# Delta-rule attention on Trainium2: one joint 128x128 product a level for two chunks, with steps split by batch and a new order of issue

### What does this kernel compute?

```python
q = x @ Wq + bq
k = kr / jnp.maximum(jnp.linalg.norm(kr, axis=-1, keepdims=True), 1e-12)   # kr = x @ Wk + bk
v = x @ Wv + bv
def step(S, inp):
    q_t, k_t, v_t, a_t, b_t, g_t = inp
    Sk = jnp.einsum('bij,bj->bi', S, k_t)
    S_new = a * (S - b * (Sk[:, :, None] * k_t[:, None, :])) + b * (v_t[:, :, None] * k_t[:, None, :])
    o = jnp.einsum('bi,bij->bj', q_t, S_new) * g_t
    return (S_new, o)
_, outs = jax.lax.scan(step, S0, seq)          # seq: 256 tokens
return jnp.swapaxes(outs, 0, 1) @ Wo + bo
```

### Which lines change?

The rows of the second chunk are put in reversed order of their 16-row blocks (the host reorders `x`, and reorders the result back), so that its inverse has its new blocks below the diagonal where the first chunk has them above. `W` is the sum of both chunks' U, and one product a level serves both chunks; this is done for all three levels (`LEVELS = 3`), and the 64x64 products of the last one are gone. M then holds half of each chunk. Views with reversed blocks (`turned`) are read by several products, three of which are split in two, and the transposed blocks go to DRAM in four transfers per unit in place of one. GpSimd gets one addition a batch for W. Nearly every step now takes one batch (`u, p`), or one half of a batch, in place of a unit's two, with a place of its own in the order; all places are new. The table loads of ScalarE, the negated betas and the aggregation of the statistics became steps of their own.

```diff
-        def schedule(steps):
-            order = sorted((at + PERIOD * u, at, u) for at in steps for u in range(UNITS))
-            for _, at, u in order:
-                steps[at](u)
+            for name, step in steps.items():
+                for u in range(UNITS):
+                    if isinstance(AT[name], tuple):
+                        order += [(at + PERIOD * u, at, u, part, step) for part, at in enumerate(AT[name])]
...
-        LEVELS = 2
+        LEVELS = 3
...
+        def turned(ap):
+            return ap.rearrange("p (b r) -> p b r", r=BLK)[:, ::-1, :]
...
+        def alternate(pair, w, late):
+            return bass.AP(pair.tensor, pair.offset + (P if late else 0),
+                           [pair.ap[0], [2 * w, P // 2 // w], [w - P if late else P + w, 2], [1, w]])
...
             def half_product(n):
-                        for j, c in ((0, slice(0, P)), (1, slice(T, T + P))):
-                            last = pe.matmul(h[p][:, j * P:(j + 1) * P], U[s][:, c], M[u % R2][:, 2 * p + j, :],
-                                             start=True, stop=True)
-                        last.then_inc(s_Zp[n], 1)
+                    pe.matmul(h[p][:, 2 * P:3 * P], W[p][:, :], M[u % R2][:, p, :], start=True,
+                              stop=True).then_inc(s_Zp[n], 1)
...
             def off_diagonal(n):
-                        for j in range(NT):
-                            last = pe.matmul(h[p][:, (2 + j) * P:(3 + j) * P], Z[p][:, j, :], N[u % R2][:, 2 * p + j, :],
-                                             start=True, stop=True)
-                        last.then_inc(s_Np[n], 1)
+                    pe.matmul(h[p][:, 3 * P:4 * P], Z[p][:, :], alternate(inverses(u, p), w, True), start=True,
+                              stop=True).then_inc(s_Np[n], 1)
...
-            def half_product_last(u):
-                        last = pe.matmul(h[p][64:P, j * 64:(j + 1) * 64], U[s][0:64, j * T + 64:j * T + P],
-                                         M[u % R2][0:64, 2 * p + j, 0:64], start=True, stop=True)
-            def off_diagonal_last(u):
-                        last = pe.matmul(h[p][0:64, 256 + j * 64:256 + (j + 1) * 64], Z[p][64:P, j, 0:64],
-                                         N[u % R2][64:P, 2 * p + j, 64:P], start=True, stop=True)
...
             def gram(u, p):
-                    pe.matmul(f0[p][:, 0:T], kT[p][:, 0:P], kT[p][:, :], start=True, stop=True)
-                    pe.matmul(f0[p][:, T:T + P], kT[p][:, P:T], kT[p][:, P:T], start=True, stop=True).then_inc(s_G, 1)
+                pe.matmul(f0[p][:, 0:P], kT[p][:, 0:P], kT[p][:, 0:P], start=True, stop=True)
+                pe.matmul(f0[p][:, P:T], kT[p][:, 0:P], turned(kT[p][:, P:T]), start=True, stop=True)
+                pe.matmul(f0[p][:, T:T + P], kT[p][:, P:T], turned(kT[p][:, P:T]), start=True,
+                          stop=True).then_inc(s_G, 1)
...
             def values_queries(u, p):
-                    pe.matmul(f1[p][:, T:2 * T], vT[s][:, 0:P], qT[s][:, :], start=True, stop=True).then_inc(s_B0p, 1)
+                pe.matmul(f1[p][:, T:T + P], vT[s][:, 0:P], qT[s][:, 0:P], start=True, stop=True)
+                pe.matmul(f1[p][:, T + P:2 * T], vT[s][:, 0:P], turned(qT[s][:, P:T]), start=True,
+                          stop=True).then_inc(s_B0p, 1)
...
             def read_out(u, p):
-                    pe.matmul(h[p][:, 0:T], kn[s][:, 0, :], Pm[p][:, 0:T], start=True, stop=False)
-                    pe.matmul(h[p][:, P:T], kn[s][:, 1, :], Pm[p][:, T:T + P], start=False,
+                pe.matmul(h[p][:, 0:P], kn[s][:, 0, :], Pm[p][:, 0:P], start=True, stop=True)
+                pe.matmul(h[p][:, P:T], kn[s][:, 0, :], turned(Pm[p][:, P:T]), start=True, stop=False)
+                pe.matmul(h[p][:, P:T], kn[s][:, 1, :], turned(Pm[p][:, T:T + P]), start=False,
...
+            def joined_decays(u, p):
+                pool.tensor_tensor(straight(W[p][:, :]), turned(U[s][:, P:T]), turned(U[s][:, T:T + P]), ALU.add
+                                   ).then_inc(s_W, 1)
...
             def Z_out(n):
-                        act.copy(Z[p][:, :, :], h[p][:, 0:2 * P]).then_inc(s_Z[n], 1)
+                    act.copy(Z[p][:, :], h[p][:, 2 * P:3 * P]).then_inc(s_Z[n], 1)
...
             def joined(n):
                         dve.copy_predicated(
-                            columns(N[u % R2][:, 2 * p:2 * p + 2, :].rearrange("p j c -> p (j c)"), w, 1),
-                            columns(h[p][:, 2 * P:4 * P], w, 1)).then_inc(s_N[n], 1)
+                        alternate(inverses(u, p), w, True),
+                        h[p][:, 3 * P:4 * P].rearrange("p (i j c) -> p i j c", j=2, c=w)).then_inc(s_N[n], 1)
...
             def inverse_out(u):
-                for dram, src in ((N_dram, Xb), (M_dram, XbT)):
-                    sp.dma_start(diagonal(dram), src[:, :, :]).then_inc(s_Xo, 16)
+                sp.dma_start(diagonal(N_dram), Xb[:, :, :]).then_inc(s_Xo, 16)
+                for p in range(CH):
+                    for t in range(NT):
+                        at = (NT * p + t) * NB + t
+                        sp.dma_start(early_diagonal(M_dram, p, t), XbT[at:at + NB - 1:2, :, :]).then_inc(s_XTo, 16)
```

More of the change, by code:

```diff
@@ L240, in phase_attention @@
         s_X = sem("inverse_blocks")
[L241 to L246, removed]
+        s_W = sem("W")
+        s_Zp = [sem(f"Z_product{n}") for n in range(LEVELS)]
+        s_Z = [sem(f"Z{n}") for n in range(LEVELS)]
+        s_Np = [sem(f"N_product{n}") for n in range(LEVELS)]
+        s_N = [sem(f"N{n}") for n in range(LEVELS)]
+        s_NT = [sem(f"N_turned{n}") for n in range(LEVELS - 1)]
+        s_M = [sem(f"M{n}") for n in range(LEVELS - 1)]
         s_A0p = sem("A0_product")
@@ L325, in load_weights @@
                         sp.dma_start(dst, w.partition_broadcast(P)).then_inc(s_lw, 16)
[L327 to L358, removed]
+            def load_x(u, p):
+                b = CH * u + p
+                if u >= RX:
+                    sp.wait_ge(s_xn, NT * (b - CH * RX + 1))
+                    if own(b - CH * RX):
+                        sp.wait_ge(s_x2o[slot(b, RX)], 16)
+                sp.dma_start(x[slot(b, RX)][:, :, :], rows(A["x"], b)).then_inc(s_x[slot(b, RX)], 16)
@@ L360, in blocks_in, with U_out @@
+            def U_out(u, p):
+                b = CH * u + p
+                sp.wait_ge(s_U, NT * (b + 1))
+                if u and p == 0:
+                    sp.wait_ge(s_Gi, 32 * u)
+                sp.dma_start(turned_rows(U_dram, p),
+                             U[slot(b, R2)][:, P:3 * P].rearrange("p (a c) -> p a c", a=NT)
+                             ).then_inc(s_Uo, 16)
             def blocks_in(u):
@@ L393, in first_of_next, with store @@
                 sp.dma_start(K.cx[0:LASTV, KT - 1, :], own_ctx[(KT - 1) * P:OWN * V, :]).then_inc(K.s_cx, 16)
-            def store(u):
-                if u == UNITS - 1:
+            def store(u, p):
+                b = CH * u + p
+                if u == UNITS - 1 and p == 0:
                     first_of_next()
[L398 to L403, removed]
@@ L405, in _ @@
-            load_x(0)
-            load_xT(0)
-            sp.wait_ge(s_w, 16 * WEIGHTS)
-            load_x(1)
-            load_xT(1)
-            load_ctx(0)
+                if own(b):
+                    sp.wait_ge(s_x2, NT * (b + 1))
+                    sp.dma_start(rows(x2, b), x[slot(b, RX)][:, :, :]).then_inc(s_x2o[slot(b, RX)], 16)
+                sp.wait_ge(s_xn, NT * (b + 1))
+                sp.dma_start(rows(xn3, b), xno[slot(b, R2)][:, :, :]).then_inc(s_out[slot(b, R2)], 16)
+            for p in range(CH):
+                load_x(0, p)
@@ L411, in _ @@
+            for p in range(CH):
+                load_xT(0, p)
+            sp.wait_ge(s_w, 16 * WEIGHTS)
+            for p in range(CH):
+                load_x(1, p)
+            for p in range(CH):
+                load_xT(1, p)
+            for p in range(CH):
+                load_ctx(0, p)
             for u in range(2, FIRST_LOADS):
-                load_x(u)
+                for p in range(CH):
+                    load_x(u, p)
             sp.wait_ge(s_c, CONSTS)
-            for dram in (N_dram, M_dram):
-                for j in range(2 * CH):
+            for dram, many in ((N_dram, 2 * CH), (M_dram, CH)):
+                for j in range(many):
@@ L622, in keys_out, with key_squares @@
-            def keys_out(u):
-                for b, p in batches(u):
-                    act.wait_ge(s_ktr, b + 1)
-                    act.copy(kT[p][:, :], f0[p][:, 0:T]).then_inc(s_kT, 1)
-            def queries_out(u):
+            def key_squares(u, p):
+                b = CH * u + p
+                act.wait_ge(s_kab, b + 1)
+                if u:
+                    act.wait_ge(s_kn, NT * CH * u)
+                for t in range(NT):
+                    act.activation(sq[p][:, t, :], kab[p][:, t, 0:C], ACT.Square,
```

(185 more changed lines are left out.)

779 lines of the change are left out of this document (341 added, 438 removed), and 30 rows, old and new, of the table AT.

### What did one profiled run look like?

One profiled execution on the slowest core, in us unless ns is written; L12 is line 12 of the kernel. 1 busy time (PEld: TensorE's weight loads), 2 busy tenths in 40 slices (PEclk: granted clock), 3 DMA queues, 4 the chain that ended last, 5 costly groups with the idle time before them and its releaser, 6 DMA issues. The chain is left out here.

```text
span 1723.9 us, 31512 instructions; the slowest of 8 cores (1718.5 to 1723.9 us)
## 1 busy us (share of the span) xinstructions
PE 1540.3 (89%) x10024; PEld 1195.0 (69%) x10024; DVE 1220.2 (71%) x3426; ACT 949.1 (55%) x2442; POOL 802.4 (47%) x1677
## 2 busy tenths in 40 slices
PE   6699999999999999999999969999967878886686
PEld 5588888888888888888888854444445656664575
DVE  4366777777777767676666456999967887773696
ACT  2355556565555556565555538889943544553342
POOL 3556465565656465565646325798621111210122
PEclk9899999999999999999999979999977998998698
DMA  5335343423323232323322127322210031000110
GB/s 144 83 105 144 108 128 93 116 76 90 98 74 101 85 101 80 106 77 86 101 74 76 51 90 203 97 82 74 61 49 25 7 91 56 7 19 13 37 49 31
DMA packets 223390, 137.52 MB, mean 80 GB/s; under 512 B 76162, under 2 KB 220714, under 8 KB 223226
## 3 DMA queue, kind: packets, MB, share of 16 engines
q1 hardware_dynamic: 221562, 134.66, 27.5%
q10 hardware_dynamic: 1664, 0.86, 0.2%
HBM read 93.85 MB, written 41.63 MB: 79 GB/s over the span
## 5 line engine op out<-in xcount | busy, mean ns | idle before, releaser
L1023 PE MATMUL a_f<-a_xT,a_Wqgv 128*128 128x256 f32 x768 | 178.9, 383 | 0.1
L465 POOL TENSOR_TENSOR a_rstd<-a_mv,a_lneps 128x4 f32<-128x4 f32 x96 | 19.3, 201 | 311.0 <-DVE a_mv L766 310.3
L1023 PEld LDWEIGHTS a_f<-a_xT,a_Wqgv 128*128 128x128 f32 x768 | 141.1, 190 | 23.0 <-issue 6.3
L758 DVE BATCH_NORM_STATS2 a_stats<-a_x 128x6 f32<-128x256 f32 x384 | 134.1, 411 | 8.5 <-DMA a_x<-in_x 8.5
L504 POOL TENSOR_TENSOR a_Xb<-a_Xb,a_outer 32x14 f32<-32x14 f32 (+6 forms) x448 | 114.2, 255 | 35.1
L500 POOL TENSOR_TENSOR a_outer<-a_Xb,a_Gb 32x14 f32<-32x14 f32 (+6 forms) x448 | 112.2, 251 | 35.3
L1503 PE MATMUL b_g<-b_xT,k_wg 128*128 128x512 bf16 (+1 forms) x384 | 115.8, 383 | 14.0 <-DVE b_h L1456 13.1
L1456 DVE SCALAR_TENSOR_TENSOR b_h<-b_u,b_su,b_si 128x512 f32<-128x512 f32 (+1 forms) x128 | 92.8, 740 | 32.5 <-ACT b_si L1406 20.4
L1443 DVE TENSOR_REDUCE b_parts<-b_h 128x1 f32<-128x1024 f32 x96 | 115.7, 1207 | 0.0
L1503 PE MATMUL b_u<-b_xT,k_wu 128*128 128x512 bf16 (+1 forms) x384 | 115.1, 381 | 0.0
L706 ACT COPY a_x1T<-a_g 128x512 f32<-128x512 f32 x64 | 37.5, 586 | 125.8 <-PE a_g L1169 125.8
(11 more groups left out here) (370 smaller groups left out, 4300.9 us busy)
## 6 DMA issues: line engine op xcount, KB each, us to landing
a_x<-in_x SPq DMA_DIRECT2D x64, 256.0 KB, 3.9
a_xT<-in_xT SPq DMA_DIRECT2D x64, 256.0 KB, 4.3
xn_scratch<-a_xno SPq DMA_DIRECT2D x64, 256.0 KB, 2.2
b_x<-xn_scratch SPq DMA_DIRECT2D x21, 512.0 KB, 4.0
a_U_rows<-a_U SPq DMA_DIRECT2D x64, 128.0 KB, 1.8
a_N<-a_N_rows SPq DMA_DIRECT2D x32, 256.0 KB, 2.8
a_M<-a_M_rows SPq DMA_DIRECT2D x32, 256.0 KB, 3.3
h_scratch<-b_h SPq DMA_DIRECT2D x8, 768.0 KB, 6.9
```

The costliest lines, as they stand in the source:

```text
L758: dve.bn_stats(stats[n][p][:, t, :], x[s][:, t, :]).then_inc(s_st[n], 1)
L1023: last = pe.matmul(bank[:, at:at + T], Wqgv[:, m, k, :], xT[s][:, k, :], start=k == 0, stop=k == ND - 1)
```

### How fast was the old version?

| | us |
|---|---|
| median of 3 runs | 1729.44 |
| lowest, highest | 1726.88, 1740.67 |
| the profiled execution's own time | 1725.67 |
| its span in the trace (slowest core) | 1723.9 |
| spans of the eight cores | 1718.5 to 1723.9 |

### What was expected?

TensorE was taken to bound the attention stage. Removed products (1.40 us a batch) less splits (0.03 to 0.8), reordering zero, gave 1.0 us times 64 batches, 64 us: likeliest 1665 us, range 1640 to 1706.

### What happened to the run time?

The edit saved 4.6% of the run time.

| | before | after |
|---|---|---|
| median, us | 1735.06 (4 runs, 1726.88 to 1740.91) | 1655.12 (4 runs, 1651.19 to 1659.65) |
| ratio | | 0.9543, 95% interval 0.9487 to 0.9599 |
| profiled execution, us | 1725.67 | 1656.53 |
| its span in the trace, us | 1723.9 | 1654.4 |
| spans of the cores, us | 1718.5 to 1723.9 | 1630.4 to 1654.4 |

What follows compares the result with a forecast made beforehand.

Steps and rivals of the forecast that it cites:

- TensorE bounds the stage, and work taken off it counts: Attention stage: TensorE busy 296.36 of each 300 us, so removed work shortens it almost one for one while its queue stays filled.
- Splitting and reordering counted as zero: Attention stage: splitting steps by batch adds few semaphore waits and gives in-order queues finer grain; size zero.
- The sum, net 0.6 to 1.37 us a batch, taken as 1.0: TensorE in the attention stage: removed products less split costs, 1.0 us a batch times 64 batches, 64 us.
- The removed products: Level products on TensorE: six full ones replace eight full and four 64x64 ones, saving 1.40 us a batch.
- The three splits: Gram, value-query and readout products: each 256-column product becomes two of 128, giving back 0.03 to 0.8 us a batch.
- the forecast 64 us: Whole kernel: total saving expected from TensorE's work in the attention stage, 1.0 us times 64 batches.
- VectorE's third copy costs nothing: VectorE gets a third predicated copy; with no engine but TensorE near full, it should cost nothing.
- The slower side: TensorE's queue head behind unfinished work: 3.5 us waits in 32 units, a loss of 48, 1777 us; slower chance 0.08.

### Why the time fell, and where the prediction was right and wrong

The main cause: the joint products take 1.05 us a batch off TensorE, which sets the pace of the stage, and the staggered order (each batch's part of a step at a place of its own) puts other products into the time in which a batch waits for its copies, so that the saving shortens the stage. Neither did it alone. With the removed products put back into the new kernel, it ran at 0.9929 of the time before, with the joint products in two versions of the old coarse order (both batches of a unit side by side) at 1.0036 and, in one execution, 1.0145, and with both changes at 0.9543. Put at the new places but with both batches of a step together again, the kernel was back at 0.9929: 67 of the 79 us hang on the staggering. A coarse order tuned for the joint products was not tried, so what the best one would reach is not shown.

**TensorE bounds the stage, and work taken off it counts (right, under a condition that was only half said).** The prediction had the saving shorten the stage almost one for one, as long as TensorE's queue stays filled. Putting the removed work back cost 67 us, so in the new kernel nearly every microsecond of TensorE's work is paid. In the kernel before it was less so: it was listed as busy for 98.8% of the time, yet four transposes between two levels took 0.81 us from start to start where four cost 0.43 us unhindered. The Trainium skill has the reason on its page "Perfetto Trace Analysis", section "Tensor Engine Instruction (MATMUL, LD_WEIGHTS)": the start of a TensorE record is a real event, its end is estimated from the instruction's size. The traces agree, in that a product is listed with 0.39 us where the next one starts 0.22 us later, and that a hop (from one step of the levels on TensorE to the next) with 0.44 us of work shows at most 0.17 us of idle time in 0.8 us. The same page, under "Identifying the Most-Contended Engine", warns against reading headroom from the busy share of products; here the share was 98.8% in the kernel before, with those waits in it, and 98.0% in the new kernel, which has 8% less work a unit (2.39 of 29.71 us). In the coarse orders with the joint products it did fall, to 92%.

**Splitting and reordering counted as zero (wrong; this step failed).** The prediction held that splitting the steps by batch "adds few semaphore waits and gives the in-order queues finer grain; I count it as zero". The runs show that most of the gain hangs on it. A level is a chain of hops from TensorE through ScalarE or VectorE and back. In the coarse order the two batches pass through a hop together. With the joint products a hop there took 0.74 to 0.88 us with 0.44 us of TensorE's work in it; with twice that work, in the kernel before, the product hops of the second level had taken 1.07 and 1.11 us, and those of the last level, with its smaller products, 0.79 and 0.80. So only part of the removed work shortened a hop, and waits elsewhere took the rest: TensorE was busy for 92% of the time, and the kernel was no faster than before. With the parts together at the new places TensorE idled for 35.5 us in 500, of which 13.0 stood between two levels and the rest in the attention and the readout. The staggered order puts other products, such as 0.87 us of the value projection, between a batch's hops.

**The sum, net 0.6 to 1.37 us a batch, taken as 1.0 (right in sign, one term mis-sized).** The removed products were priced at 1.40 us a batch from the busy times of their groups; start-to-start times give 1.24, and putting them back cost 67/64 = 1.05 us (about 0.23 us for a full product and 0.15 for a 64x64 one, which had been read as 0.20 in hops that held a wait). The three splits (a 256-column product made into two of 128 columns, for the reversed blocks) were priced at 0.03 to 0.8 us from the same busy times. They cost 0.005 us each by their starts, and taking all three back changed nothing that could be measured (0.9556 against 0.9543, with intervals of 0.009 and 0.006 either way). The upper bound came from reading a group's busy time as its cost; groups that stand alone are listed with the overlapping end of each record. So the forecast 64 us came near the 67 that the work is worth because two errors offset each other (the products priced too high, the splits too), and the order's own 12 us (0.9929 with the old work) make up the measured 79. That it came so near was luck.

**VectorE's third copy costs nothing (right here, not in general).** The last level's result is now copied by VectorE, where ScalarE did it. In the new kernel it doesn't hold TensorE up noticeably. With the joint products in the coarse order it stood behind 2.03 us of normalisation and 1.27 us of scaling, and TensorE waited 24.4 us for it in 500 us. After some of these waits, in 7 of 16 units, TensorE's granted clock was at half for 3 to 4 us, which cost an estimated 20 us or more over the stage. Moving the copy ahead moved the wait to another product (22.4 us), so it was no cause by itself; the 19 us that this gained are about what the clock gave back.

**The slower side (not met, but its mechanism is real).** The prediction named a head of TensorE's queue behind unfinished work as the way to lose. That is what the joint products did at the old places, where TensorE idled for 1.4 to 1.5 us a unit at one product; the prediction had put 3.5 us.

**What the new kernel does not get.** On core 3 a unit fell by 2.76 us, 2.39 for the work and 0.37 for the order, 85.5 us over the stage. The slowest core of the profile got less, for its clock was lower early in the stage (below). That the same happens in the timed executions was not shown; their cores lie 18 to 24 us apart.

### What carries over to other kernels?

In a software pipeline with in-order queues, price an instruction by the starts of its neighbours, not by its listed length, and measure each hop between engines beside the work that lies in it: where the hop is longer than the work, removing work gives less than its price until other work is put there. A change that removes work and a change that staggers the parts of a step should be judged together; here each alone moved the time by under 1.5%, both by 4.6%. When a moved instruction ends a wait, look where the wait went before counting it as gained.

### What did the runs show of the hardware?

**Small products are dear.** Four records of 64x64 (two float32 products) took 0.37 us from start to start in the kernel with the work put back, 0.185 us a product, where a 128x128 product took 0.22 us:

```profile
512.25 0.44 PE L1162 MATMUL a_h<-a_M,a_W 64*64 64x64 f32 x4
512.62 0.49 PE L1165 MATMUL a_h<-a_M,a_W 128*128 128x128 f32 x2
512.95 0.39 PE L1166 MATMUL a_h<-a_M,a_W 128*128 128x128 f32 x2
```

The full product right behind them took 0.33 us. By the run with only these put back a 64x64 product cost 0.15 us. The Trainium skill, page "FP8 and Floating Point Precision", section "TensorE Precision Notes", has true float32 as four passes through the array. Four passes of 128 columns at 2.4 GHz are an estimated 0.213 us, with which the measured 0.22 agrees; four of 64 columns would be 0.107, and there the measured 0.15 to 0.185 decides.

**Reversed blocks are read at full speed.** Products with reversed 16-column blocks as the moving operand (L1147) take the same 0.22 us as straight ones (L1146).

**A granted clock of 0.81 on two cores.** Between 80 and 200 us cores 0 and 1 of the new kernel had a granted clock of 0.81, the same in nearly every 20 us of it, which is neither of the two levels 1.2 and 2.4 GHz (0.5 and 1); the other six had 0.97 to 1.00. In the 20 us from 40 us on TensorE of core 1 had been busy for 5.3 us, at a granted clock of 0.57, and that of core 3 for 6.0 us at 0.61; from 60 us on both were busy nearly throughout. From 200 us on core 1 had 1.00 under the same work. Cores 0 and 3, 80 to 200 us:

```profile
80.00:200.00 120.00, 119.44 (x714) 108.94 (x713) 85.57 (x270) 63.21 (x215) 75.27 (x193) 0.81 0.43 120
...
80.00:200.00 120.00, 116.27 (x792) 102.58 (x791) 97.19 (x313) 70.45 (x245) 81.93 (x203) 1.00 0.46 132
```

Core 0 issued 714 records in that time and core 3 issued 792; core 1's last first-chunk product began at 933.4 us against 913.8 on core 3. All eight cores of the profile of before had 1.00 from 80 to 250 us. The Trainium skill, page "TensorE: Matmul & The Clock Gate", section "Seeing it yourself", tells of a peak-current limiter that takes a whole die to 13/16 of the clock, 81.2%, once three of its cores run dense products. The level agrees, the extent does not: here two cores of a die had it and the other two had not, it ended while the products went on, and in the profile of before, with the same load on all eight cores, none had it. Why it came stays open.
